# Attention and feed-forward windows on TensorE: S chunks in pairs, column-half LayerNorm statistics, and two w1 groups taken k by k

**Trace summary.** One profiled execution on the slowest core, in us unless ns is written; L12 is line 12 of the kernel. 1 busy time (PEld: TensorE's weight loads), 2 busy tenths in 40 slices (PEclk: granted clock), 3 DMA queues, 4 the chain that ended last, 5 costly groups with the idle time before them and its releaser, 6 DMA issues.

```text
span 3072.0 us, 46760 instructions; the slowest of 8 cores (3063.0 to 3072.0 us)
## 1 busy us (share of the span) xinstructions
PE 2949.9 (96%) x15147; PEld 1364.6 (44%) x15147; DVE 1449.6 (47%) x2441; ACT 1522.3 (50%) x2151; POOL 426.1 (14%) x550
## 2 busy tenths in 40 slices
PE   4599999999999999999999999999999999999996
PEld 1244444444444444444444444444444444455553
DVE  4445545454545453434344343534353534216776
ACT  3445464545455463534353545354444535127777
POOL 4030302021111202020202020202111110000000
PEclk8699999999999999999999999999999999999998
DMA  7987664657383747545454544453635353744553
GB/s 174 165 216 206 178 183 146 178 159 189 128 220 124 187 140 163 175 131 172 131 162 131 162 121 147 133 159 112 180 112 168 109 164 104 237 115 131 165 158 117
DMA packets 187291, 480.30 MB, mean 156 GB/s; under 512 B 82096, under 2 KB 90416, under 8 KB 179248
## 3 DMA queue, kind: packets, MB, share of 16 engines
q1 hardware_dynamic: 170832, 412.88, 41.7%
q0 software_dynamic: 12192, 49.75, 11.0%
q10 hardware_dynamic: 4032, 14.68, 1.5%
HBM read 467.81 MB, written 72.35 MB: 176 GB/s over the span
## 4 chain that ended last, share of the span: by engine, by line
PE 90%; DMA 5%; issue 2%; DVE 2%; ACT 1%; POOL 1%; SPq 0%; DVEq 0%; ACTq 0%; POOLq 0%
PE ps L808 36%; PE ps L925 20%; PE ps L836 10%; PE ps L905 5%; PE ps L1045 3%; PE ps L938 3%; PE ps L1054 3%; PE ps L886 3%; DMA W<-wqks 1%; PE ps L1086 1%; DMA w1sl<-w1s 1%; PE ps L1072 1%; DMA w2sl<-w2s 1%; PE ps L1023 1%; DMA w1sl<-w 1%
## 5 line engine op out<-in xcount | busy, mean ns | idle before, releaser
L808 PE MATMUL ps<-h2n,w1sl 128*128 128x512 bf16 x5472 | 1231.2, 380 | 10.5 <-DMA w1sl<-w 5.4
L808 PEld LDWEIGHTS ps<-h2n,w1sl 128*128 128x128 bf16 x5472 | 531.6, 98 | 637.2 <-issue 20.1
L925 PE MATMUL ps<-ffn,w2sl 128*128 128x512 bf16 x2816 | 652.8, 379 | 6.6 <-DMA w2sl<-w2s 4.0
L1397 DVE SCALAR_TENSOR_TENSOR ffn<-ps,c_cols,gel 128x512 bf16<-128x512 f32 x336 | 252.1, 750 | 693.2 <-PE ps L808 512.7
L1181 ACT ACTIVATE gel<-ps,c_cols 128x512 bf16<-128x512 f32 x336 | 230.7, 687 | 424.6 <-PE ps L808 423.4
L925 PEld LDWEIGHTS ps<-ffn,w2sl 128*128 128x128 bf16 x2816 | 266.9, 98 | 330.1 <-issue 31.7
L1201 ACT ACTIVATE pT<-ps,negm 128x1024 bf16<-128x1024 f32 (+3 forms) x312 | 319.1, 1077 | 21.0 <-PE ps L886 20.1
L714 POOL TENSOR_TENSOR t<-qc,tab 128x512 f32<-128x512 bf16 x128 | 162.8, 1272 | 873.6 <-ACT qc L1104 681.9
L1101 ACT ACTIVATE sqb<-ps 128x512 bf16<-128x512 f32 x128 | 76.3, 596 | 273.0 <-PE ps L836 273.0
L836 PE MATMUL ps<-W,yl 128*128 128x512 bf16 x752 | 195.6, 383 | 7.0 <-DMA W<-wqks 5.9
L836 PE MATMUL ps<-W,yh 128*128 128x512 bf16 x752 | 195.3, 383 | 0.0
(11 more groups left out here) (162 smaller groups left out, 2722.1 us busy)
## 6 DMA issues: line engine op xcount, KB each, us to landing
w1sl<-w1s SPq DMA_DIRECT2D x337, 512.0 KB, 5.0
w2sl<-w2s SPq DMA_DIRECT2D x120, 704.0 KB, 4.9
W<-wqks SPq DMA_DIRECT2D x45, 1024.0 KB, 8.8
x<-x SPq DMA_DIRECT2D x32, 512.0 KB, 4.4
out<-x SPq DMA_DIRECT2D x32, 512.0 KB, 3.1
w1s<-w POOLq DMA_DIRECT2D x29, 512.0 KB, 12.7
xr<-x ACTq DMA_DIRECT2D x24, 512.0 KB, 5.2
tab<-tabs SPq DMA_DIRECT2D x16, 512.0 KB, 6.7
```

Of the source, the lines that this page charges most:

```text
L808: mm = pe.matmul(out=PS[:, 2 * (k % 2) + ga, :], lhsT=w1sl[K % 4][:, kc, ga * 128:(ga + 1) * 128], rhs=h2n[:, kc, :], start=(kc == 0), sto ...
L925: mm = pe.matmul(out=PS[:, c % 2, :], lhsT=w2sl[C % 3][:, fk, :], rhs=ffn[:, fk, :], start=(fk == 0), stop=(fk == PAIRS - 1))
L1397: dve.scalar_tensor_tensor(out=ffn[:, k, :], in0=PS[:, 2 * (k % 2) + 1, :], scalar=b1_c(s // NW, 1, k), in1=gel[k % 2][:], op0=ALU.add, op ...
```

**Starting point.**

| | before |
|---|---|
| time, median of 3 runs | 3075.59 us (3075.27 to 3342.21) |
| the profiled execution | 3073.57 us |
| its span, slowest core | 3072.0 us |
| spans of the 8 cores | 3063.0 to 3072.0 us |
| mean granted TensorE clock, all cores | 0.983 to 0.988 |
| PE busy | 2949.9 us (96%) |
| ACT busy | 1522.3 us (50%) |
| DVE busy | 1449.6 us (47%) |
| POOL busy | 426.1 us (14%) |
| chain that ended last | PE 90%, DMA 5%, issue 2%, DVE 2%, ACT 1% |

**Computes.**

```python
x = L0_attn_x                                   # (8, 4096, 1024)
xn = layernorm(x)
s = attn_ref(xn)        # linear attention in a band of 256 tokens, then a LayerNorm
g = silu(ffn_ref(xn))   # two layers, l = 0 and 1, of the following
x = x + s * g

def layer(x):                                   # DIM 1024, 8 heads of 64, window 512
    h = shift_token(x)                          # upper half of the columns one token later
    q, k, v = split(h @ wqkv)
    q, k = rotary_xpos(l2norm(q) * qs, l2norm(k) * ksc)
    o = local_attention(q, k, v)                # this window of 512 and the one before, softmax
    x = x + o @ wo
    h = shift_token(x)
    mu = h.mean(-1); var = h.var(-1)
    h = (h - mu) / sqrt(var + 1e-05) * lg + lb
    a, g = split(h @ w1 + b1)                   # 2 x 2730 columns, padded to 22 pairs of 128
    h = a * gelu(g)
    return x + h @ w2 + b2
```

**Change tried.** S chunks: TensorE's loop over the slots of the attention stage goes two slots at a time. It issues both chunks' S matmuls, then the PV matmuls and w2 matmuls of both slots. The tables that place PV, the denominators and the w2 matmuls are new; 121 instead of 81 of a five-chunk window's w2 matmuls stand in the slots, 6 more between wo and the statistics, and 43 instead of 89 after the statistics. The last two w2 groups of a step go to banks 6 and 7.

Statistics: the sum is taken with 64 columns of ones into partitions 0 to 63 of bank 4, the sum of squares into partitions 64 to 127 of bank 5. ScalarE squares and copies the mean, VectorE works on 64 partitions, and the Exp is written to both halves. The square of each of the 8 column chunks has a buffer of its own, and the normalization is (y - mean) * rs instead of y * rs - mean * rs, with the first two subtractions ahead of rs.

w1: the first two pairs (four column groups, banks 0 to 3) are taken k by k in every step, four matmuls for each k chunk of h2n; before, only in the first step.

```diff
--- before.py
+++ after.py
@@ -122,20 +122,19 @@
        ([(5, 128, 512)], (128, 512), (128, 256), (128, 256)),
        ([(6, 256, 512)], (256, 512), (256, 384), (128, 256)),
        ([(7, 384, 512)], (384, 512), (384, 512), (128, 256))]
-PV_SLOT5 = {2: ((0, 0),), 3: ((0, 1),), 4: ((0, 2),), 5: ((0, 3),), 6: ((0, 4),),
-            9: ((1, 0), (1, 1)), 10: ((1, 2),), 11: ((1, 3), (1, 4)),
-            14: ((2, 0), (2, 1)), 15: ((2, 2),), 16: ((2, 3), (2, 4)),
-            19: ((3, 0), (3, 1), (3, 2), (3, 3)), 20: ((3, 4),)}
-PV_SLOT4 = {2: ((0, 0),), 3: ((0, 1),), 4: ((0, 2),), 5: ((0, 3),),
-            8: ((1, 0),), 9: ((1, 1), (1, 2), (1, 3)),
-            13: ((2, 0), (2, 1), (2, 2)), 14: ((2, 3),),
-            16: ((3, 0), (3, 1), (3, 2), (3, 3))}
-DEN_SLOT5 = {6: 0, 11: 1, 16: 2, 19: 3}
-DEN_SLOT4 = {4: 0, 9: 1, 14: 2, 15: 3}
-FILL5 = {1: 13, 2: 1, 3: 1, 4: 1, 5: 1, 6: 1, 7: 3, 8: 11, 12: 3, 13: 11, 17: 3, 18: 11, 19: 2,
-         20: 19}
-FILL4 = {1: 13, 2: 1, 5: 4, 6: 11, 7: 2, 9: 1, 10: 2, 11: 10, 12: 1, 14: 2, 15: 17, 16: 18}
-WO_FILL = {1: 1, 3: 2, 5: 3}
+PV_SLOT5 = {1: ((0, 0),), 2: ((0, 1),), 3: ((0, 2),), 4: ((0, 3),), 5: ((0, 4),),
+            7: ((1, 0), (1, 1)), 8: ((1, 2),), 9: ((1, 3),), 10: ((1, 4),),
+            12: ((2, 0), (2, 1)), 13: ((2, 2),), 14: ((2, 3),), 15: ((2, 4),),
+            17: ((3, 0), (3, 1)), 18: ((3, 2),), 19: ((3, 3),), 20: ((3, 4),)}
+PV_SLOT4 = {1: ((0, 0),), 2: ((0, 1),), 4: ((0, 2),), 5: ((0, 3),), 7: ((1, 0), (1, 1)),
+            8: ((1, 2),), 9: ((1, 3),), 11: ((2, 0), (2, 1)), 12: ((2, 2),), 13: ((2, 3),),
+            15: ((3, 0),), 16: ((3, 1), (3, 2), (3, 3))}
+DEN_SLOT5 = {5: 0, 10: 1, 15: 2, 19: 3}
+DEN_SLOT4 = {5: 0, 9: 1, 13: 2, 15: 3}
+FILL5 = {0: 15, 1: 1, 2: 6, 3: 1, 4: 6, 5: 1, 6: 14, 8: 6, 9: 1, 10: 17, 12: 4, 13: 1, 14: 6, 15: 1,
+         16: 14, 18: 6, 19: 3, 20: 18}
+FILL4 = {0: 15, 1: 1, 3: 5, 5: 17, 6: 1, 7: 2, 9: 17, 10: 1, 11: 2, 13: 17, 14: 1, 15: 3, 16: 18}
+WO_FILL = {1: 1, 3: 2, 5: 3, 7: 4}
...
@@ -210,10 +209,18 @@
     if 0 <= n < NSTEP:
         for j in range(4 * nch(n) + 1):
             e.append(e[-1] + fill_slot(n).get(j, 0))
-        for x in (2, 2, 2):
+        for x in (2, 2, 2, 6):
             e.append(e[-1] + x)
     e.append(176)
     return e
+
+
+FIRST = [(kc, b) for kc in range(NKC) for b in range(4)]
+FIRST_L = FIRST[:24] + [(kc, b) for g in range(2) for kc in (6, 7) for b in (2 * g, 2 * g + 1)]
+
+
+def w2_bank(s, c):
+    return c if c >= 6 and s < NSTEP - 1 else c % 2
...
-    nb = at("nb", [128, 512], F32, R1 + 8192)
-    ysq = [at(f"ysq{i}", [128, 512], BF16, R1 + (10240, 11264, 4096, 5120)[i]) for i in range(4)]
+    mean = at("mean", [128, 512], F32, R1 + 8192)
+    ysq = [at(f"ysq{i}", [128, 512], BF16,
+              R1 + (10240, 11264, 4096, 5120, 16384, 17408, 18432, 19456)[i]) for i in range(8)]
...
-    def pe_first(pe):
+    def pe_first(pe, s):
         for k in range(2):
-            pe.wait_ge(d_f1[k], 16)
-        pe.wait_ge(q1_ev, 8)
-        for kc in LN_SEQ:
-            pe.wait_ge(a_h2, LN_SEQ.index(kc) + 1)
-            for b in range(4):
-                mm = pe.matmul(out=PS[:, b, :],
-                               lhsT=w1sl[b // 2][:, kc, (b % 2) * 128:(b % 2) * 128 + 128],
-                               rhs=h2n[:, kc, :], start=(kc == LN_SEQ[0]), stop=(kc == LN_SEQ[-1]))
-                if kc == LN_SEQ[-1]:
-                    mm.then_inc(pe_w1, 1)
+            K = s * PAIRS + k
+            if s == 0:
+                pe.wait_ge(d_f1[k], 16)
+            else:
+                pe.wait_ge(d_w1[K % 4], 16 * len(range(PRE + (K - PRE) % 4, K + 1, 4)))
+        if s == 0:
+            pe.wait_ge(q1_ev, 8)
+        else:
+            pe.wait_ge(v_yc, s * 8 - 2)
+        for kc, b in FIRST if s < NSTEP - 1 else FIRST_L:
+            if b % 4 == 0:
+                pe.wait_ge(a_h2, s * 8 + kc + 1)
+            mm = pe.matmul(out=PS[:, b, :],
+                           lhsT=w1sl[(s * PAIRS + b // 2) % 4][:, kc, (b % 2) * 128:(b % 2) * 128 + 128],
+                           rhs=h2n[:, kc, :], start=(kc == 0), stop=(kc == NKC - 1))
+            if kc == NKC - 1:
+                mm.then_inc(pe_w1, 1)
...
-        if k < 2:
-            if s:
-                pe.wait_ge(v_yc, s * 8 - 1 if k == 0 else s * 8)
-        else:
-            pe.wait_ge(v_ff, K - 1)
+        pe.wait_ge(v_ff, K - 1)
         for ga in range(2):
             if ga == 1 and s + 2 < NW and k in p1h_at(s + 2):
                 pe_p1(pe, s + 2, k)
-            if k == 0 and ga == 1 and s:
-                pe.wait_ge(v_yc, s * 8)
             for kc in range(NKC):
-                if k == 0 and ga == 0:
-                    pe.wait_ge(a_h2, s * 8 + kc + 1)
...
+                if w2_bank(s, c) >= 6:
+                    pe.wait_ge(a_ex, CB[s + 2])
+                elif c >= 2:
...
-            mm = pe.matmul(out=PS[:, c % 2, :], lhsT=w2sl[C % 3][:, fk, :], rhs=ffn[:, fk, :],
+            mm = pe.matmul(out=PS[:, w2_bank(s, c), :], lhsT=w2sl[C % 3][:, fk, :], rhs=ffn[:, fk, :],
...
         pe.wait_ge(a_ex, CB[n + 1])
         for kc in range(NKC):
             pe.wait_ge(v_y, n * 8 + kc + 1)
-            pe.matmul(out=PS[:, 4, :], lhsT=ones_m[:], rhs=hv(kc, n % NW, 0, 512),
+            pe.wait_ge(a_ysq, n * 8 + kc + 1)
+            pe.matmul(out=PS[0:64, 4, :], lhsT=ones_m[:, 0:64], rhs=hv(kc, n % NW, 0, 512),
                       start=(kc == 0), stop=(kc == NKC - 1))
-            pe.wait_ge(a_ysq, n * 8 + kc + 1)
-            pe.matmul(out=PS[:, 5, :], lhsT=ones_m[:], rhs=ysq[kc % 4][:],
+            pe.matmul(out=PS[64:128, 5, :], lhsT=ones_m[:, 0:64], rhs=ysq[kc][:],
                       start=(kc == 0), stop=(kc == NKC - 1)).then_inc(pe_st, 1)
...
-            for j in range(J + 1):
-                if j < J:
-                    pe_chunk(pe, n, j)
-                for p, ci in pv_slot(n).get(j, ()):
-                    pe_pvp(pe, n, p, ci)
-                if n == 0 and j in P1H_FIRST:
-                    pe_p1(pe, 1, j)
-                if s >= 0:
-                    pe_fill(pe, s, e[j], e[j + 1])
+            for j in range(0, J + 1, 2):
+                slots = [q for q in (j, j + 1) if q <= J]
+                for q in slots:
+                    if q < J:
+                        pe_chunk(pe, n, q)
+                for q in slots:
+                    for p, ci in pv_slot(n).get(q, ()):
+                        pe_pvp(pe, n, p, ci)
+                    if n == 0 and q in P1H_FIRST:
+                        pe_p1(pe, 1, q)
+                    if s >= 0:
+                        pe_fill(pe, s, e[q], e[q + 1])
             pe_wop(pe, s, n, e)
             pe_stats(pe, n)
             if s >= 0:
-                pe_fill(pe, s, e[J + 4], e[J + 5])
+                pe_fill(pe, s, e[J + 5], e[J + 6])
...
-            if kc >= 4:
-                act.wait_ge(pe_st, n * 8 + kc - 3)
-            act.activation(out=ysq[kc % 4][:], in_=hv(kc, w, 0, 512), func=AF.Square
+            act.activation(out=ysq[kc][:], in_=hv(kc, w, 0, 512), func=AF.Square
                            ).then_inc(a_ysq, 1)
         act.wait_ge(pe_st, n * 8 + 8)
-        act.activation(out=rs[:], in_=PS[:, 4, :], func=AF.Square).then_inc(a_ln, 1)
-        act.wait_ge(v_ln, 2 * n + 1)
-        act.activation(out=rs[:], in_=rs[:], func=AF.Ln, bias=eps[:]).then_inc(a_ln, 1)
-        act.wait_ge(a_ln, 3 * n + 2)
-        act.activation(out=rs[:], in_=rs[:], func=AF.Exp, scale=-0.5).then_inc(a_ln, 1)
+        act.activation(out=rs[64:128, :], in_=PS[0:64, 4, :], func=AF.Square).then_inc(a_ln, 1)
+        act.activation(out=mean[0:64, :], in_=PS[0:64, 4, :], func=AF.Copy).then_inc(a_mn, 1)
+        act.activation(out=mean[64:128, :], in_=PS[0:64, 4, :], func=AF.Copy).then_inc(a_mn, 1)
+        act.wait_ge(v_ln, n + 1)
+        act.activation(out=rs[64:128, :], in_=rs[64:128, :], func=AF.Ln, bias=eps[64:128, :]
+                       ).then_inc(a_ln, 1)
+        act.wait_ge(a_ln, 5 * n + 2)
+        act.activation(out=rs[0:64, :], in_=rs[64:128, :], func=AF.Exp, scale=-0.5
+                       ).then_inc(a_ln, 1)
+        act.wait_ge(a_ln, 5 * n + 3)
+        act.activation(out=rs[64:128, :], in_=rs[64:128, :], func=AF.Exp, scale=-0.5
+                       ).then_inc(a_ln, 2)
...
-    def dve_lnk(dve, n, kc):
-        J = n * 8 + kc
+    def dve_sub(dve, n, kc):
         if kc >= 4:
             dve.wait_ge(a_h2, n * 8 + kc - 3)
-        dve.tensor_tensor(out=efd[kc % 4][:], in0=hv(kc, n % NW, 0, 512), in1=rs[:], op=ALU.mult
-                          ).then_inc(v_e, 1)
-        dve.wait_ge(v_e, J + 1)
-        dve.tensor_tensor(out=efd[kc % 4][:], in0=efd[kc % 4][:], in1=nb[:], op=ALU.subtract
+        dve.tensor_tensor(out=efd[kc % 4][:], in0=hv(kc, n % NW, 0, 512), in1=mean[:],
+                          op=ALU.subtract).then_inc(v_e, 1)
+
+    def dve_mul(dve, n, kc):
+        dve.wait_ge(v_e, n * 8 + kc + 1)
```

(54 more changed lines are left out.)

**Forecast.** The prediction took TensorE as the bound (96% busy) and summed 3075.6 - 30 (S chunks) - 24 (statistics) plus some 8 us of new exp waits to 3030 us, with 3016 to 3053 us in 8 of 10 cases.

**After the run.** Run time went down by 0.84%.

| | before | after |
|---|---|---|
| median of the runs | 3075.64 us | 3048.95 us |
| ratio of the runs, 95% interval | | 0.9916 [0.9903, 0.9929] |
| the profiled execution, slowest core | 3072.0 us | 3046.3 us |
| PE busy | 2949.9 us | 2903.2 us |

A forecast was written before the change was run, and what follows sets the result against it.

The forecast's parts named there:

- TensorE is the bound, and only time out of its stream counts: Whole kernel around the change: TensorE 96% busy, 90% of the chain, with no middle-window waits above a few microseconds in total.
- The statistics, 24 us: LayerNorm statistics: 16 matmuls go from 3.45 to 1.95 us if column halves run side by side, 1.5 us x 16.
- Tile changes at the S chunks, 30 us: Attention windows: pairing S chunks saves changes of about 0.22 us there and back, 2.0 us in 14 windows, 1.5 in two.
- Plus some 8 us for new short waits on the exps: Attention slots: exps of 1.08 us each, now two per pair, add some 8 us of short waits to the sum.
- The normalization hides behind 43 w2 matmuls and k by k w1: After the statistics: last h2n at about 14.5 us, needed at 15.3; no wait, but a margin under 1 us.
- The way to a slower kernel, 0.4 us of wait per pair for exps or masks: Attention: about 156 pairs each wait 0.4 us, 62 us, eating both savings and ending at 3084 us; no chance of its own.

**Why the prediction was right in its range and high in its gain.**

I forecast 3030 us (3016 to 3053), a gain of 46 us. It was 3048.95 us, a gain of 26.7.

**Main cause of the outcome.** The gain is the LayerNorm statistics run as two column halves side by side: with them alone at full width again the kernel took 0.9982 of the time before instead of 0.9916, so some 20 of the 26.7 us hang on them (15 to 26 by the intervals). The pairs of S chunks added little: with them undone, and the w2 matmuls back in their old slots, the kernel took 0.9940, 7 us above the changed one with an uncertainty as large. They did save 27.6 us of tile changes, and gave 25.5 us of that back as new waits ahead of PV matmuls.

**TensorE is the bound, and only time out of its stream counts.** Right. The matmuls that were moved from one stage to another cost the same 0.2158 us each in both, and the differences of the stages add up to 26 us, that of the whole span.

**The statistics, 24 us.** Right, also in size. A step's statistics went from 3.45 to 1.95 us with the tile changes at both ends, as forecast: 1.5 us in 16 steps, 24 us by the trace, 20 us by the run that put them back to full width.

**Tile changes at the S chunks, 30 us.** Pairs were to halve the changes between full and 64-row matmuls. Right, a little high. A change costs 0.10 us, not 0.11, and 588 of them became 312: 27.6 us.

**"Plus some 8 us for new short waits on the exps".** This term of the sum failed, in size and in cause, and it makes up some 17 of the 19 us by which the forecast gain was too high. The attention stages' waits grew from 29.0 to 54.5 us, 25.5 us instead of 8. And hardly one of them is ended by an exp: TensorE's waits for exps before S were 4.5 us and became 2.1. What ends them is VectorE, with masks (no such wait before, 6.5 us after) and with o_asm, the attention output that it takes from the PV banks (5.1 to 13.7 us). Before, S was one chunk ahead all the time, and ScalarE was idle only 21.0 us ahead of exps. With pairs it idles 128.5 us, and a chunk must go through S, exp (1.1 us), mask (0.3 to 0.4 us) and PV nearly within one pair's stretch, where VectorE also has the two halves of o_asm (1.4 us) and the evictions of w2 groups (0.75 us). The new table of the five-chunk windows ends the w2 groups in even slots (2, 6, 10 and 16 ahead of the last), so each of these evictions stood between the two masks of a pair. With the evictions moved behind the second mask, and nothing else changed, the kernel took 0.9875 of the time before, 12.6 us less than the changed one. So half of the new waits came from the order of VectorE's program, not from the pairs as such. What is left are mostly waits for o_asm: 13.8 us in that run, 5.1 before the change. Three of them, 1.1 us each by the matmuls' starts, stand in the first window of the second layer, with its four-chunk table; in the chain an exp (0.9 us) and ScalarE's three steps for the denominators (1.8 us) stand right ahead of o_asm there. And in the first window of all, which has no w2 matmuls to put between, TensorE's waits for o_asm grew from 4.4 to 9.3 us, and all its waits by some 3. That these could be had by other tables was not tried.

**The normalization hides behind 43 w2 matmuls and k by k w1.** Right, but not by its own sum: the first h2n at 6 us and one more per 1.3 us give 15.1 us for the last and not the 14.5 that was written, only 0.2 us ahead of the 15.3 at which it was needed. It came 13.9 us after the statistics, since they came 1.2 us apart and the last two closer, and no wait stood there. With the first four w1 column groups taken one after the other instead, the kernel took 1.0086 of the time before, 52 us above the changed one.

**The way to a slower kernel, 0.4 us of wait per pair for exps or masks.** The mechanism was near the real one: waits inside a pair, though for masks, evictions and o_asm and hardly for exps. Its size was 25.5 us over about 156 pairs, 0.16 us each, under half of what it needed.

A small rest was in no term: the stages of w1 and the units grew by 3.6 us on average. The slowest core's waits for w1 transfers grew from 10.1 to 14.8 us and for the q, k, v weights from 5.9 to 9.0. No run isolated this.

**What to carry to other kernels.**

When work is issued in larger batches to save changes of tile shape, count the changes from the rows, but then walk one batch through every engine behind it: the engine that was one piece ahead no longer is, and any side job that stands between two pieces of a batch in an in-order engine's program now lies on the way. Move such side jobs behind the last piece of the batch. Two accumulations with the same number of rows, whose outputs can be cut to 64 partitions, are worth running as column halves where TensorE is the bound, as here; and moving filler work away from a latency is free only if the consumer is reordered to take its inputs as they come.

**What the runs showed of the hardware.**

- Matmuls with 64 of 128 columns into partitions 0 to 63 and 64 to 127 run fully side by side: starts 3 ns apart, 0.21 us per pair of 512 columns each. The change from full matmuls to such halves and back costs 0.09 to 0.10 us each way, as much as to the 64-row matmuls of S.
- With the first four w1 groups taken one after the other, TensorE waited for the normalized values: four waits, none above 1 us and 3.2 us together, within 5.4 us were followed by 3.4 us at half the granted clock (0.50), though TensorE was busy again. On the core shown the clock fell so 14 times between 300 and 2500 us, 12 of them at these waits. In the changed kernel the profiled core had a granted clock of 1.00 in all of that time, and no other core had more than one such fall. So the 52 us that the order of the w1 groups cost are more than the waits alone. The Trainium skill's page "TensorE: Matmul & The Clock Gate" (section "HAM oscillation — how this bites in real kernels") states that idle stretches between matmuls bring the clock back to half; the trace agrees that the clock falls to half, but where the page's example is one long wait for a transfer, here four pauses, each under 1 us by the profile, came before the fall.
